# A decoder layer's three-stage pipeline on one core: the order of ScalarE's and VectorE's steps within a round

## The chip, the cores and the metric

The kernel runs on one core of one Trainium2 chip. The metric is the device time of one execution in microseconds. The profile is one profiled execution of the same program. Engines are TensorE (PE in the rows, PEld for its weight loads), VectorE (DVE), ScalarE (ACT), GpSimd (POOL) and SyncE (SP), which issues the DMAs.

## The reference

A post-layernorm decoder layer over x of shape (4, 512, 512):

```
x = layernorm(x + gated_delta_attention(x))
x = layernorm(x + wkv(x, ctx))
x = layernorm(x + routed_low_rank_ffn(x))
```

The attention takes most of the time. Cut to what matters:

```
mixed = silu(causal_conv4(x @ w_qkv));  z = x @ w_z     # q, k: 16 heads, v, z: 32 heads, of 128
q, k = l2norm(q) * 128**-0.5, l2norm(k);  beta = sigmoid(x @ w_b);  g = -exp(A_log) * softplus(x @ w_a + dt_bias)
for each token:   S = S * exp(g);  S = S + k (x) ((v - k.S) * beta);  o = q.S
og = o * silu(z);   out = (og * rsqrt(mean(og * og) + eps) * norm_w) @ w_out
```

## The kernel before, in words

The attention works on one key head (two value heads) and one chunk of 128 tokens at a time, for all four batch rows: NS = 16 heads x NC = 4 chunks = 64 steps. The recurrence within a chunk is turned into matrix work. A step passes through three stages, and a **round** r runs all three at once, on different steps: the *state* stage of step r, the *solve* stage of step r+1 (a triangular inverse), and the *ahead* stage of step r+2 (projections, convolution, gates). At every fourth round (r+3 divisible by 4: rounds 1, 5, 9, ...) the weights of the head that comes next are also split in a high and a low part (*fresh*). The engines are not started by each other except through semaphores: each engine has a list of steps for a round, written out by hand, and works it off strictly in that order. What matters of them:

- TensorE, one round: turn_kq (L333), read (L409, L415), gram (L343), project 0 (L485), delta, by_token, project 1, output, update (L453), project 2, project 3, gate 0, 1, 2 (L494), x_part 0 (L364), gate 3, y_part 0 (L378), turn (L461), x_part 1 (L367), out 0 (L473), y_part 1, out 1, join_a (L385), out 2, join_b (L393), out 3. project and gate take turns in PSUM banks 0 and 1: gate 0 waits for the "y" of project 2 (it takes the same bank), gate 2 for the "y" of project 3.
- ScalarE: **project** j copies a projection to xb (L650) and, times the last tap, to conv (L654, which counts "y"). **silu** j (L669) waits for VectorE's taps j. **lengths** (L626) squares the gated output O and sums it; it waits for both "og" of the round. **normed** (L635) scales O by ron. **turn** (L643) evicts the transposed output, **gate** (L675) the gates. **split** k (L683) writes w_hi of weight part k from w_raw. **join_a** (L580) and **join_b** (L584) evict the two last products of the inverse; **lengths_kq** (L558, L563) opens the next round.
- VectorE: **read** (L752), **gram** (small factors L762 to L770, M at L782, P at L790), **taps** 0 (L929, three instructions for each j), **base** (L800 to L832, the 16x16 inverses, on blocks of M that SyncE brings through memory as N), **output** (L880, L883: the second L883 of a round completes "og"; L888 in the first chunk of a head, where there is no state yet), **update** (L899), **factors** (L909 to L915, waits for lengths; GpSimd's ron at L1000 follows), **x_part** and **y_part** (L840 to L869), **out** b (L919, the accumulation of the output), **decays** (L736, two scans that give E, and L740), **split** k (L935, w_lo from w_raw and w_hi).
- SyncE: the two w_raw buffers are loaded twice per head; part 2 waits for w_lo 0 and part 3 for w_lo 1. The decay of step r+2 waits until decays(r+1) has run.
- GpSimd: the small powers, De (L993), and the halo copies of each projection, in the order of the projections.

Of the kernel before, what the change touches and what calls it, by code (L numbers as in the profile page):

```python
# [237 lines left out]
def attention(nc, a, t, banks, scratch, on):  # L238
# [310 lines left out]
    def scalar(act):  # L549
# [95 lines left out]
        def project(s, j):  # L645
            bank = banks[j % 2]
            xb, y = t["xb"][:, j], t["conv"][:, j]
            act.wait_ge(on["proj"], 4 * s + j + 1)
            act.wait_ge(on["halo"], 4 * s + j + 1)
            act.activation(xb[:, :, TAPS - 1:], bank[:].rearrange("p (b t) -> p b t", b=B), ACT.Copy).then_inc(on["xb"], 1)  # L650
            act.wait_ge(on["d_conv"], 16 * (s // NC + 1))
            if s:
                act.wait_ge(on["silu"], 4 * s + j - 3)
            act.activation(y, bank[:], ACT.Copy, scale=t["convw"][:, j, TAPS - 1:]).then_inc(on["y"], 1)  # L654

        def silu(s, j):
            kq, y3 = two("kq", s), t["conv"][:, j].rearrange("p (b t) -> p b t", b=B)
            act.wait_ge(on["tap"], 12 * s + 3 * j + 3)
            if j < 2:
                if s >= 2:  # L660
                    act.wait_ge(on["gram"], 2 * (s - 2) + 2)
                    if (s - 2) % NC:
                        act.wait_ge(on["QS"], 2 * (later(s - 2) + 1))
                dst = kq[:, :, 1 - j, :]
            else:
                if s:
                    act.wait_ge(on["v_turned"], 2 * (s - 1) + j - 1)
                dst = t["vT"][:, j - 2]
            act.activation(dst, y3, ACT.Silu).then_inc(on["silu"], 1)  # L669

        def gate(s, half):
            act.wait_ge(on["z"], 2 * s + half + 1)
            if s >= 2:
                act.wait_ge(on["og"], 2 * (s - 2) + 2)
            act.activation(two("sz", s)[:, 2 * half:2 * half + 2].rearrange("p b j d -> p (b j d)"), banks[half][:],  # L675
                           ACT.Silu).then_inc(on["z_read"], 1)

        def split(s, k):
            if s % NC == 0:
                if s:  # L680
                    act.wait_ge(on["z"], 2 * s)
                act.wait_ge(on[f"d_w{k % 2}"], 16 * (2 * (s // NC) + k // 2 + 1))
                act.activation(t["w_hi"][:, k], t["w_raw"][:, k % 2], ACT.Copy).then_inc(on["w_hi"], 1)  # L683

        for r in range(-3, NS):
            state, solve, ahead, fresh = r >= 0, 0 <= r + 1 < NS, 0 <= r + 2 < NS, r + 3 < NS
            if solve:
                lengths_kq(r + 1)
            if state:
                read(r)  # L690
            if ahead:
                project(r + 2, 0)
            if state:
                delta(r)
            if solve:
                by_token(r + 1)
            if ahead:
                project(r + 2, 1)
            if state:
                update(r)  # L700
            if ahead:
                silu(r + 2, 0)
                project(r + 2, 2)
            if state:
                lengths(r)
            if ahead:
                project(r + 2, 3)
                gate(r + 2, 0)
            if state:
                normed(r)  # L710
            if ahead:
                silu(r + 2, 1)
                silu(r + 2, 2)
            if state:
                turn(r)
            if ahead:
                gate(r + 2, 1)
            if fresh:
                split(r + 3, 0)
            if solve:  # L720
                join_a(r + 1)
            if ahead:
                silu(r + 2, 3)
            if fresh:
                split(r + 3, 1)
            if solve:
                join_b(r + 1)
            if fresh:
                split(r + 3, 2)
                split(r + 3, 3)  # L730

    def vector(dve):
# [101 lines left out]
        def x_part(s, n):  # L834
            x8 = blocks8(solve_bank(0))
            if n == 0:
                dve.wait_ge(on["d_Tc"], 16 * (s + 1))
            else:
                dve.wait_ge(on["Tc"], s + 1)
            dve.transpose(Uc[:], Tc[:]).then_inc(on["Uc"], 1)  # L840
            dve.wait_ge(on["X"], 2 * s + n + 1)
            if n == 0:
                op = dve.tensor_tensor(Xc[:], x8, below, ALU.mult)
            else:
                for q in (1, 3):
                    op = dve.tensor_scalar(Xc[rows(q)], x8[rows(q)], -1.0, None, ALU.mult)
            op.then_inc(on["Xc"], 1)
# [42 lines left out]
        def update(s):  # L890
            if s % NC == 0:
                return
            for half in range(2):
                dve.wait_ge(on["SD"], 2 * s + half + 1)
                dve.wait_ge(on["QS"], 2 * (later(s) + 1))
                dve.wait_ge(on["d_ends"], 16 * (s + 1))
                for i in range(4):
                    b, j = divmod(4 * half + i, HJ)
                    op = dve.scalar_tensor_tensor(out=St[:, b, j], in0=St[:, b, j], scalar=two("ends", s)[:, j, b:b + 1],  # L899
                                                  in1=banks[4 + half][:, i * C:(i + 1) * C], op0=ALU.mult, op1=ALU.add)  # L900
                op.then_inc(on["S_next"], 1)

        def factors(s):
            f = t["f"]
            dve.wait_ge(on["ss"], s + 1)
            dve.wait_ge(on["wq"], s + 1)
            if s:
                dve.wait_ge(on["ron"], s)
            dve.tensor_tensor(f[:], t["ss"][:], wq(s), ALU.mult).then_inc(on["f"], 1)  # L909
            dve.wait_ge(on["f"], 4 * s + 1)  # L910
            dve.tensor_scalar(f[:], f[:], 1.0 / DH, EPS_NORM, ALU.mult, ALU.add).then_inc(on["f"], 1)
            dve.wait_ge(on["f"], 4 * s + 2)
            dve.reciprocal(f[:], f[:]).then_inc(on["f"], 1)
            dve.wait_ge(on["f"], 4 * s + 3)
            dve.tensor_tensor(f[:], f[:], wq(s), ALU.mult).then_inc(on["f"], 1)  # L915
# [5 lines left out]
        def taps(s, j):  # L921
            xb, y3 = t["xb"][:, j], t["conv"][:, j].rearrange("p (b t) -> p b t", b=B)
            for i in range(TAPS - 1):
                n = 12 * s + 3 * j + i
                if i == 0:
                    dve.wait_ge(on["y"], 4 * s + j + 1)
                else:
                    dve.wait_ge(on["tap"], n)
                dve.scalar_tensor_tensor(out=y3, in0=xb[:, :, i:i + C], scalar=t["convw"][:, j, i:i + 1], in1=y3,  # L929
                                         op0=ALU.mult, op1=ALU.add).then_inc(on["tap"], 1)  # L930

        def split(s, k):
            if s % NC == 0:
                dve.wait_ge(on["w_hi"], 4 * (s // NC) + k + 1)
                dve.tensor_tensor(t["w_lo"][:, k], t["w_raw"][:, k % 2], t["w_hi"][:, k], ALU.subtract).then_inc(on["w_lo"], 1)  # L935

        for r in range(-3, NS):
            state, solve, ahead, fresh = r >= 0, 0 <= r + 1 < NS, 0 <= r + 2 < NS, r + 3 < NS
            if state:
                read(r)  # L940
            if solve:
                gram(r + 1)
            if ahead:
                taps(r + 2, 0)
            if solve:
                base(r + 1)
            if state:
                output(r)
                update(r)
                factors(r)  # L950
            if ahead:
                taps(r + 2, 1)
                taps(r + 2, 2)
            if solve:
                x_part(r + 1, 0)
                y_part(r + 1, 0)
                x_part(r + 1, 1)
                y_part(r + 1, 1)
            if fresh:
                split(r + 3, 0)  # L960
            if state:
                out(r, 0)
            if ahead:
                taps(r + 2, 3)
            if fresh:
                split(r + 3, 1)
            if state:
                out(r, 1)
            if ahead:
                decays(r + 2)  # L970
            if state:
                out(r, 2)
                out(r, 3)
            if fresh:
                split(r + 3, 2)
                split(r + 3, 3)

    def gpsimd(pool):
# [534 lines left out]
```

## Time and profile before

| | |
|---|---|
| median of 3 runs | 3515.45 us (3513.62 to 3515.68) |
| the profiled execution's own time | 3515.45 us, span 3513.6 us |
| TensorE busy (matmuls) | 3108.4 us, 88% of the span |
| VectorE busy | 2788.0 us, 79% |
| ScalarE busy | 1715.2 us, 49% |
| GpSimd busy | 926.4 us, 26% |
| attention rounds | from about 116 us to about 2985 us of the span |

The rows below are of three kinds. A timeline row has the start in us, the time in us, the engine, the line and operation, what it writes and reads, how many instructions were merged, and in brackets how long the engine was idle before it and what it waited for. A row of a stretch has the busy time of each engine, the granted clock of TensorE and the DMA share. Rounds are told apart by the line L333, with which TensorE starts one; rounds 5 to 8 stand for all heads.

### The profile page before, as it was taken

What the parts mean: (1) busy time and instruction counts of PE and PEld (TensorE: products, weight loads), DVE (VectorE), ACT (ScalarE), POOL (GpSimd) and SP (SyncE); (2) the same over time, 40 slices, a digit from 0 to 9 for tenths busy, and PEclk for the clock granted to TensorE, in tenths of its full rate; (3) what the DMA queues carried; (4) which work ended last, traced back from release to release, by engine and by line L of the source; (5) the groups of instructions that cost most, each with busy time, mean ns of one, the idle gap of its engine ahead of it and who ended that gap; (6) DMA issues with size and microseconds to landing.
All of it is one profiled execution on the core that took longest, in us unless ns stands there. A gap on an engine that the chain in (4) does not pass through costs nothing. (4 is left out here: it accounts for less than half of the span.)

```text
span 3513.6 us, 75469 instructions
## 1 busy us (share of the span) xinstructions
PE 3108.4 (88%) x27888; PEld 2331.0 (66%) x27888; DVE 2788.0 (79%) x6451; ACT 1715.2 (49%) x5514; POOL 926.4 (26%) x1345
## 2 busy tenths in 40 slices
PE   2799999999999999999999999999999997347888
PEld 0677777777777777777777777777777775123344
DVE  4678788878787878787878787878787875799985
ACT  3455555555555555555555555555555553222221
POOL 0122222222222222222222222222222221455540
PEclk7899999999999999999999999999999997578899
DMA  5333333332323232323332323232333320200000
GB/s 212 120 96 86 93 88 93 87 92 83 96 85 97 79 100 83 99 84 96 86 94 81 102 71 99 78 99 84 94 88 94 88 85 10 82 14 19 18 12 15
DMA packets 398221, 288.44 MB, mean 82 GB/s; under 512 B 230016, under 2 KB 361216, under 8 KB 379904
## 3 DMA queue, kind: packets, MB, share of 16 engines
q1 hardware_dynamic: 397856, 283.62, 27.0%
q8 instruction: 223, 3.65, 0.4%
q14 instruction: 142, 1.16, 0.1%
HBM read 232.84 MB, written 50.73 MB: 81 GB/s over the span
## 5 line engine op out<-in xcount | busy, mean ns | idle before, releaser
L929 DVE SCALAR_TENSOR_TENSOR conv<-xb,convw,conv 128x512 f32<-128x512 f32 x768 | 570.7, 750 | 90.5 <-ACT conv L654 72.2
L473 PE MATMUL bank<-wout,onT 128*128 128x512 f32 x1024 | 511.2, 623 | 22.0 <-issue 22.0
L485 PE MATMUL bank<-x_hi,w_hi 128*128 128x512 f32 x1024 | 431.9, 422 | 17.8 <-DVE w_lo L935 15.1
L983 POOL TENSOR_TENSOR small<-small,half 128x4 f32<-128x4 f32 x64 | 64.6, 1010 | 1361.5 <-DVE small L762 1361.5
L650 ACT ACTIVATE xb<-bank 128x512 f32<-128x512 f32 x256 | 151.9, 594 | 513.2 <-PE bank L485 303.4
L485 PE MATMUL bank<-x_hi,w_lo 128*128 128x512 f32 x1024 | 401.7, 392 | 0.0
L485 PE MATMUL bank<-x_lo,w_hi 128*128 128x512 f32 x1024 | 401.1, 392 | 0.0
L993 POOL TENSOR_SCALAR De<-Dl,small 128x128 f32<-128x128 f32 x512 | 368.0, 736 | 119.2 <-ACT Dl L607 119.2
L494 PE MATMUL bank<-w_hi,x_hi 128*128 128x256 f32 x1024 | 297.2, 290 | 11.3 <-ACT conv L654 11.3
L494 PE MATMUL bank<-w_lo,x_hi 128*128 128x256 f32 x1024 | 289.2, 282 | 0.0
L494 PE MATMUL bank<-w_hi,x_lo 128*128 128x256 f32 x1024 | 288.7, 282 | 0.0
L473 PEld LDWEIGHTS bank<-wout,onT 128*128 128x128 f32 x1024 | 175.6, 191 | 165.2 <-issue 154.1
L1013 POOL COPY halo<-xb 128x12 f32<-128x12 f32 x256 | 69.8, 273 | 697.0 <-ACT xb L650 697.0
L485 PEld LDWEIGHTS bank<-x_hi,w_hi 128*128 128x128 f32 x1024 | 193.7, 189 | 56.0 <-issue 18.4
L485 PEld LDWEIGHTS bank<-x_hi,w_lo 128*128 128x128 f32 x1024 | 193.1, 189 | 43.4
L485 PEld LDWEIGHTS bank<-x_lo,w_hi 128*128 128x128 f32 x1024 | 193.8, 189 | 38.0
L494 PEld LDWEIGHTS bank<-w_hi,x_hi 128*128 128x128 f32 x1024 | 195.1, 191 | 20.0 <-ACT conv L654 15.0
L580 ACT ACTIVATE xf<-bank 64x512 f32<-64x512 f32 x64 | 37.9, 592 | 333.5 <-PE bank L385 333.5
L494 PEld LDWEIGHTS bank<-w_lo,x_hi 128*128 128x128 f32 x1024 | 195.5, 191 | 2.5
L494 PEld LDWEIGHTS bank<-w_hi,x_lo 128*128 128x128 f32 x1024 | 195.3, 191 | 0.0
L919 DVE TENSOR_TENSOR acc<-bank,acc 128x512 f32<-128x512 f32 x256 | 170.2, 684 | 21.8 <-PE bank L473 19.8
L635 ACT ACTIVATE R<-O,ron 128x128 f32<-128x128 f32 x512 | 157.0, 389 | 49.0 <-POOL ron L1000 49.0
(205 smaller groups left out, 7147.0 us busy)
## 6 DMA issues: line engine op xcount, KB each, us to landing
x_hi<-x_hi_scratch SPq DMA_DIRECT2D x64, 1024.0 KB, 5.0
x_lo<-x_lo_scratch SPq DMA_DIRECT2D x64, 1024.0 KB, 8.3
decay<-decay_scratch SPq DMA_DIRECT2D x64, 512.0 KB, 5.5
M_scratch<-M SPq DMA_DIRECT2D x128, 256.0 KB, 2.3
w_raw<-in_w_proj SPq DMA_DIRECT2D x64, 384.0 KB, 5.1
Tc<-T_scratch SPq DMA_DIRECT2D x64, 128.0 KB, 2.4
wout<-in_w_out SPq DMA_DIRECT2D x16, 512.0 KB, 3.2
xT<-in_x_chunks SPq DMA_DIRECT2D x1, 4096.0 KB, 12.5
```

The source lines that it names most:

```text
L473: mm = pe.matmul(banks[4 + b][:], lhsT=onT[:, j, b, :], rhs=t["wout"][:, j, :], start=j == 0, stop=j == 1)
L485: mm = pe.matmul(banks[j % 2][:].rearrange("p (b t) -> p b t", b=B), lhsT=t[f"w_{p}"][:, k, j, :], rhs=t[f"x_{q}"][:, k], start=i == 0, st ...
L494: mm = pe.matmul(banks[half][:, i * 256:(i + 1) * 256], lhsT=t[f"x_{p}"][:, k, b, :], rhs=t[f"w_{q}"][:, k, 4:6, :], start=n == 0, stop=n ...
L580: act.activation(xf[hi].rearrange("p u s -> p (u s)"), solve_bank(0)[hi, :], ACT.Copy, scale=-1.0).then_inc(on["xf"], 1)
L635: op = act.activation(R[:, u // HJ, u % HJ], O[:, u // HJ, u % HJ], ACT.Copy, scale=t["ron"][:, u:u + 1])
L650: act.activation(xb[:, :, TAPS - 1:], bank[:].rearrange("p (b t) -> p b t", b=B), ACT.Copy).then_inc(on["xb"], 1)
L919: dve.tensor_tensor(t["acc"][:, b, s % NC, :], banks[4 + b][:], t["acc"][:, b, s % NC, :], ALU.add).then_inc(on["acc"], 1)
L929: dve.scalar_tensor_tensor(out=y3, in0=xb[:, :, i:i + C], scalar=t["convw"][:, j, i:i + 1], in1=y3, op0=ALU.mult, op1=ALU.add).then_inc(on ...
L983: pool.tensor_tensor(nk(s), n2(s)[:, 0:4], t["half"][:, 0:4], ALU.pow).then_inc(on["nk"], 1)
L993: op = pool.tensor_scalar(De[:, u // HJ, u % HJ], Dl[:, u // HJ, u % HJ], last(s)[:, u:u + 1], None, ALU.mult)
L1013: pool.tensor_copy(halo, xb[:, :, C:C + TAPS - 1]).then_inc(on["save"], 1)
```

## The change

Only the order of steps in two lists changes, ScalarE's and VectorE's. No step is added, removed or altered.

- ScalarE: lengths(r) moves ahead of project(r+2, 2); silu 1, silu 2 and silu 3 follow their projections more closely, with project 3 between silu 1 and silu 2, and gate 0 behind normed; split 2 moves ahead of join_b.
- VectorE: decays of a step moves from the end of one round (between out 1 and out 2) to the start of the next, ahead of read; taps 1 moves ahead of factors; taps 3 moves from behind out 0 to right behind taps 2, ahead of x_part 0; split 0 moves in between x_part 0 and y_part 0, split 1 stays between out 0 and out 1, split 2 moves to between out 1 and out 2.

```
@@ scalar @@
             if ahead:
                 silu(r + 2, 0)
-                project(r + 2, 2)
             if state:
                 lengths(r)
             if ahead:
+                project(r + 2, 2)
+                silu(r + 2, 1)
                 project(r + 2, 3)
-                gate(r + 2, 0)
+                silu(r + 2, 2)
             if state:
                 normed(r)
             if ahead:
-                silu(r + 2, 1)
-                silu(r + 2, 2)
+                gate(r + 2, 0)
+                silu(r + 2, 3)
             if state:
                 turn(r)
...
             if solve:
                 join_a(r + 1)
-            if ahead:
-                silu(r + 2, 3)
             if fresh:
                 split(r + 3, 1)
+                split(r + 3, 2)
             if solve:
                 join_b(r + 1)
             if fresh:
-                split(r + 3, 2)
                 split(r + 3, 3)
@@ vector @@
+            if solve:
+                decays(r + 1)
             if state:
                 read(r)
...
                 update(r)
+            if ahead:
+                taps(r + 2, 1)
+            if state:
                 factors(r)
             if ahead:
-                taps(r + 2, 1)
                 taps(r + 2, 2)
+                taps(r + 2, 3)
             if solve:
                 x_part(r + 1, 0)
+            if fresh:
+                split(r + 3, 0)
+            if solve:
                 y_part(r + 1, 0)
                 x_part(r + 1, 1)
                 y_part(r + 1, 1)
-            if fresh:
-                split(r + 3, 0)
             if state:
                 out(r, 0)
-            if ahead:
-                taps(r + 2, 3)
             if fresh:
                 split(r + 3, 1)
             if state:
                 out(r, 1)
-            if ahead:
-                decays(r + 2)
+            if fresh:
+                split(r + 3, 2)
             if state:
                 out(r, 2)
                 out(r, 3)
             if fresh:
-                split(r + 3, 2)
                 split(r + 3, 3)
```

## Rows read from the trace of the kernel before

**Rows 1.** One stretch of the attention: PE, PEld, DVE, ACT, POOL busy, clock, DMA.

```profile
500.00:2900.00 2400.00, 2285.95 (x22595) 1801.87 (x22594) 1943.65 (x4927) 1315.69 (x4442) 585.40 (x972) 1.00 0.31 90
```

**Rows 2.** Timeline of TensorE: the first L333 of rounds 5, 6, 7 and 8.

```profile
378.03 1.04 PE L333 MATMUL bank<-eye,kq 128*128 128x128 f32 x8
...
421.85 0.60 PE L333 MATMUL bank<-eye,kq 128*128 128x128 f32 x4
...
469.71 0.49 PE L333 MATMUL bank<-eye,kq 128*128 128x128 f32 x3
...
513.55 0.71 PE L333 MATMUL bank<-eye,kq 128*128 128x128 f32 x5
```

**Rows 3.** Timelines of VectorE, ScalarE and TensorE in round 5, around gate 0.

```profile
398.74 0.69 DVE L883 TENSOR_TENSOR O<-O,sz 128x512 f32<-128x512 f32 x1
...
402.80 0.17 DVE L909 TENSOR_TENSOR f<-ss,small 128x8 f32<-128x8 f32 x1 [1.30 <-ACT De L626]
...
400.32 0.31 ACT L626 ACTIVATE De<-O 128x128 f32<-128x128 f32 x1
...
402.67 0.58 ACT L650 ACTIVATE xb<-bank 128x512 f32<-128x512 f32 x1
403.15 0.67 ACT L654 ACTIVATE conv<-bank,convw 128x512 f32<-128x512 f32 x1
...
401.78 0.28 PE L494 MATMUL bank<-w_hi,x_hi 128*128 128x256 f32 x1
```

**Rows 4.** The same in rounds 6, 7 and 8: og, read, silu 0, gate, turn.

```profile
447.44 0.69 DVE L883 TENSOR_TENSOR O<-O,sz 128x512 f32<-128x512 f32 x1
...
457.35 1.09 PE L461 MATMUL bank<-eye,R 128*128 128x128 f32 x8
...
471.70 2.15 DVE L752 SCALAR_TENSOR_TENSOR R<-bank,small,Vn 128x128 f32<-128x128 f32 x8
...
491.01 0.69 DVE L883 TENSOR_TENSOR O<-O,sz 128x512 f32<-128x512 f32 x1
...
493.48 0.28 PE L494 MATMUL bank<-w_hi,x_hi 128*128 128x256 f32 x1
...
531.33 0.65 ACT L669 ACTIVATE kq<-conv 128x512 f32<-128x512 f32 x1
...
535.58 0.28 PE L494 MATMUL bank<-w_hi,x_hi 128*128 128x256 f32 x1
```

**Rows 5.** Round 5, TensorE and ScalarE: y_part 0, x_part 1, out 0, split 0.

```profile
408.81 0.75 PE L378 MATMUL bank<-Xc,Uc 32*32 32x32 f32 x64 [0.26 <-DVE Xc L843]
...
410.52 0.69 PE L367 MATMUL bank<-Tc,M 32*32 32x32 f32 x32
411.55 0.67 PE L473 MATMUL bank<-wout,onT 128*128 128x512 f32 x1 [0.34 <-issue]
...
411.82 0.85 ACT L683 ACTIVATE w_hi<-w_raw 128x768 fp32r<-128x768 f32 x1
```

**Rows 6.** ScalarE and VectorE from round 5's join_a to the last splits.

```profile
417.15 0.59 ACT L580 ACTIVATE xf<-bank 64x512 f32<-64x512 f32 x1 [4.48 <-PE bank L385]
...
422.11 0.96 DVE L935 TENSOR_TENSOR w_lo<-w_raw,w_hi 128x768 fp32r<-128x768 f32 x1 [1.43 <-ACT w_hi L683]
...
426.31 0.84 ACT L683 ACTIVATE w_hi<-w_raw 128x768 fp32r<-128x768 f32 x1 [2.88 <-DMA w_raw<-in_w_proj]
...
427.23 1.81 DVE L935 TENSOR_TENSOR w_lo<-w_raw,w_hi 128x768 fp32r<-128x768 f32 x2
```

**Rows 7.** VectorE in round 5: taps 3, then the two scans of decays.

```profile
418.36 2.32 DVE L929 SCALAR_TENSOR_TENSOR conv<-xb,convw,conv 128x512 f32<-128x512 f32 x3
...
423.59 2.33 DVE L736 TENSOR_TENSOR_SCAN E<-decay,eye 128x512 f32<-128x512 f32 x2
```

**Rows 8.** Round -1: TensorE's idle time before a projection, and the stretch after it.

```profile
123.87 0.47 PE L485 MATMUL bank<-x_hi,w_hi 128*128 128x512 f32 x1 [2.73 <-issue]
...
125.00:128.00 3.00, 3.00 (x9) 2.32 (x8) 0.00 (x0) 0.00 (x0) 0.00 (x0) 0.50 0.30 44
```

More of the change, by code:

```diff
@@ L702, in scalar @@
                 silu(r + 2, 0)
-                project(r + 2, 2)
             if state:
@@ L706, in scalar @@
             if ahead:
+                project(r + 2, 2)
+                silu(r + 2, 1)
                 project(r + 2, 3)
-                gate(r + 2, 0)
+                silu(r + 2, 2)
             if state:
@@ L711, in scalar @@
             if ahead:
-                silu(r + 2, 1)
-                silu(r + 2, 2)
+                gate(r + 2, 0)
+                silu(r + 2, 3)
             if state:
@@ L721, in scalar @@
                 join_a(r + 1)
-            if ahead:
-                silu(r + 2, 3)
             if fresh:
                 split(r + 3, 1)
+                split(r + 3, 2)
             if solve:
@@ L728, in scalar @@
             if fresh:
-                split(r + 3, 2)
                 split(r + 3, 3)
@@ L938, in vector @@
             state, solve, ahead, fresh = r >= 0, 0 <= r + 1 < NS, 0 <= r + 2 < NS, r + 3 < NS
+            if solve:
+                decays(r + 1)
             if state:
@@ L949, in vector @@
                 update(r)
+            if ahead:
+                taps(r + 2, 1)
+            if state:
                 factors(r)
             if ahead:
-                taps(r + 2, 1)
                 taps(r + 2, 2)
+                taps(r + 2, 3)
             if solve:
                 x_part(r + 1, 0)
+            if fresh:
+                split(r + 3, 0)
+            if solve:
                 y_part(r + 1, 0)
@@ L958, in vector @@
                 y_part(r + 1, 1)
-            if fresh:
-                split(r + 3, 0)
             if state:
                 out(r, 0)
-            if ahead:
-                taps(r + 2, 3)
             if fresh:
@@ L968, in vector @@
                 out(r, 1)
-            if ahead:
-                decays(r + 2)
+            if fresh:
+                split(r + 3, 2)
             if state:
@@ L974, in vector @@
             if fresh:
-                split(r + 3, 2)
                 split(r + 3, 3)
```

## The prediction

> **What bounds the kernel now.** Read first the row of the long stretch of the attention stage [rows 1]: TensorE is busy 2285.95 of 2400 us, VectorE 1943.65, ScalarE 1315.69. TensorE sets the pace, and all its idle time there is 114 us, 2.1 us for each of some 54 rounds of 44.4 us. VectorE and ScalarE have slack on average. So work saved on VectorE or ScalarE buys nothing by itself; the question is whether the new order makes TensorE wait more or less. Next read where a round starts on TensorE (the line L333) [rows 2]: rounds 5, 6 and 7 take 43.82, 47.86 and 43.84 us. With h = 4, this pattern repeats for every head, 15 times: a round r = 4k+1 in which the next head's weights are split, a long round after it, and two plain ones. Last read, for each kind of round, when TensorE starts its first gate matmul (L494) and what ScalarE and VectorE are doing then [rows 3, 4].
>
> **Part 1: lengths(r) ahead of project(r+2, 2) on ScalarE.** TensorE's gate(r+2, 0) waits until ScalarE has evicted project 2 (the third "y"). Now ScalarE does that eviction first and lengths after it. In the new order lengths comes first, and lengths waits for VectorE's second "og" (L883). In round 5, og ends at 398.74 + 0.69 = 399.43; lengths (eight squares) takes from 400.32 to 402.67 = 2.35 us; an eviction (L650 and L654) takes 402.67 to 403.82 = 1.15 us [rows 3]. So the third y ends 3.6 us after og (0.1 us for two hand-overs included), and TensorE, which reaches the gate at 401.78 now, must wait for it.
>
> og itself comes later, because **decays** now stands before read and gram at the start of the round. Decays costs two scans, 2.33 us, and two small copies, an estimated 0.2 [rows 7]. It used to stand before the last two accumulations of the round before and delayed them; VectorE started read 1.99 us into round 7 (471.70 - 469.71). In the new order I estimate that the last accumulation ends 0.95 us in (TensorE's last output projection of a round ends as the next round's L333 starts), decays at 3.5, and that read starts 1.5 us later than now. This 1.5 is the upper bound for M, for N's round trip through memory, for base and for og, which follow each other; the lower bound is 0, if M waits as long for TensorE's gram. I take the middle, 0.75. SyncE's load of the next decay waits for the same scans, but it is queued behind N's transfers, which wait for M, later than the scans: that queue does not notice.
>
> Gate start by kind of round, relative to the L333 of the round:
> Round 5: og 21.40 + 0.75 + 3.6 = 25.75 against 23.75, so 2.0 us later.
> Round 7: og 491.70 - 469.71 = 21.99, + 0.75 + 3.6 = 26.35 against 23.77, so 2.6 later [rows 4].
> Round 8 has no og to wait for (its state is new): lengths can follow silu 0, which ends at 531.98, and the third y ends 3.5 later, at 535.5; TensorE arrives at 535.58 [rows 4]. Nothing lost.
> Behind the gate, VectorE has to finish taps 1, 2 and 3 before x_part(0); three taps more are 2.32 us [rows 7], but the wait of 1.30 us for lengths ahead of factors goes, because taps 1 fills it [rows 3]. That is +1.0 and the 0.75, so +1.8 for x_part(0), about TensorE's own delay less the 0.26 us which it now waits for Xc [rows 5]. The delay that is passed on is 1.8 in round 5 and 2.4 in round 7. After it nothing makes it good: from x_part(1) to the round's end TensorE runs with no idle time but 0.34 us. Taps 3 and decays leave the end of the round, but there they only delay accumulations and silu 3, which nobody waits for in a plain round: worth nothing.
>
> **Part 2: split(r+3, 0) ahead of y_part(0) on VectorE, round 5 only.** It waits for ScalarE's w_hi 0, which stays behind turn and gate 1: 411.82 + 0.85 = 412.67 now, while TensorE starts x_part(1) (L367), which needs y_part(0)'s sum in Tc, at 410.52 [rows 5]. With the 1.8 of part 1: w_hi 0 at 414.45, w_lo 0 (0.96 [rows 6]) at 415.45, Tc (an estimated 0.5) at 415.95, and x_part(1) starts there, 5.45 us later than now. TensorE has only the transposes of turn in between, and they already fill that place now: it idles 5.45 - 1.8 = 3.6 us. What comes back is the 0.34 us of idle time ahead of out 0 (L473). Round 5 grows by 5.1 us.
>
> **Part 3: the later splits, round 6.** Now w_lo 1 ends at 423.07, its buffer's reload lets w_hi 3 start at 426.31 (3.24 us), and VectorE is free of splits at 429.04, which is 7.19 us into round 6 [rows 6]. In the new order w_lo 1 waits for w_hi 1 (0.83 to 0.85), which comes right after join_a's xf: 417.15 + 0.59 + 5.1 = 422.85, w_hi 1 at 423.7, w_lo 1 at 424.65. Hence w_hi 3 ends at 428.75 and w_lo 3 at 429.75, and round 6 starts at 421.85 + 5.1 = 426.95: VectorE is free 2.8 us into it, decays takes it to 5.4, so M and og come 1.8 us earlier than now: og at 26.28 - 1.8 = 24.5 (now 447.44 + 0.69 - 421.85 = 26.28 [rows 4]), third y and gate at 28.1. Now turn (L461) starts at 457.35, 35.50 into the round [rows 4]. From 28.1 the same work (408.81 - 401.78 - 0.26 = 6.8 us in round 5 from gate to y_part(0), and an estimated 0.7 more [rows 3, 5]) brings turn to 35.6, and VectorE's taps to about 35.7: round 6 grows by 0.2 us. What the earlier splits bring (1.8 us at VectorE) is eaten by the gate's new wait.
>
> **Sum without the clock.** 5.1 + 0.2 + 2.4 + 0 = 7.7 us per head, times 15 = 115.5; round 61 has part 1 alone (1.8) and round 62 the later decays (0.9): 118 us.
>
> **The clock.** Two gaps per head are long for TensorE: 3.6 us before x_part(1) in round 5, and in round 6 from its arrival at about 24.3 to 28.1, 3.8 us. (Round 7's 23.77 and half a microsecond for its later M give the 24.3.) The only like gap in a working stretch of the trace is one of 2.73 us in front of the first projection of round -1. After it the granted clock stood at 0.50 from 125 on (1.2 of 2.4 GHz) for at least 3 us, I take 3.2 [rows 8], and half of that is lost work: 1.6 us. The gaps that make up the long stretch's 114 us left the clock at 1.00 [rows 1]. I count both gaps as drops: 3.2 x 15 = 48 us. Round 7's gap of 2.6 us is short of the row's; it stays out of the sum (24 us more if it drops too). If no gap drops it, 48 less.
>
> The Trainium skill, "TensorE: Matmul & The Clock Gate", section "HAM oscillation", says the same of waits between bursts of matmuls: the clock falls in them and the next burst begins slow. By that rule the 48 us belong in the sum; by the rows of the long stretch alone (no drop seen) they would not, and the sum would be 118.
>
> The profiled execution took 3515.45 us (span 3513.6), which is also the median of the three runs. 118 + 48 = 166: **3681 us**.
>
> **Rivals.**
> *No loss of clock*: mechanism as above, all gaps at full clock: 3633. For it: each gap is a single one and busy matmuls stand on both sides. Against: the row after 2.73 us.
> *The collision of part 2 is hidden* (ScalarE reaches w_hi 0 early): then round 5 loses 1.8 only, and without a drop the sum is 15 x (1.8 + 0.2 + 2.4) = 66: 3582. Against: w_hi 0 ends 2 us after x_part(1) starts now, and nothing moves it up.
> *Faster*: the earlier splits are what counts. If the third y came before TensorE arrives at the gate (lengths' 2.35 us would have to be hidden), round 6 would start clean and cost what round 7 costs: 4.0 us less, 15 times, 60 us: 3455. It decides if og comes 2 us or more earlier than now in rounds 5 and 7; decays at the start speaks against it.
> *No measurable change*: TensorE has room to take up the waits. The Trainium skill, "Perfetto Trace Analysis", says that matmul busy time is a bad metric and that the weight-load share is a good one. By that rule 75% of the stretch is used and a quarter of it is room. As a mechanism of this kernel: weight loads take 1801.87 of the 2400 us, matmuls 2285.95 [rows 1], and a wait would have to be made good by matmuls that then run closer together. Against: they run as close as TensorE takes them already. 3515.
>
> **Chances.** Forecast 0.48; no loss of clock 0.30; part 2 hidden or part 1 smaller 0.08; faster 0.09; no change 0.05. A change of 0.2% (7 us) is about what a measurement of this kernel can tell from none. Slower 0.86, within 0.05, faster 0.09. The range takes in the first two cases, most of the third, and round 7's drop with longer cold stretches: 3595 to 3760.
>
> **What would show it.** Right: TensorE waits at L494 for ScalarE's L654, about 2 us in rounds 4k+1, 3.8 in 4k+2, 2.6 in 4k+3; a wait of about 3.6 us at L367 for VectorE's L854, behind w_hi and w_lo, once per head; rounds of 49, 48, 46 and 42 us, more where the clock reads 0.50. Wrong: og earlier than 21 us into plain rounds, lengths ending before TensorE arrives, or w_hi 0 done before x_part(0) ends.

## The result and the profile after

The changed kernel takes 3700.72 us (median of 4 runs, 3694.45 to 3714.76) against 3515.56 us of the kernel before: ratio 1.0533, 95% interval 1.0500 to 1.0566, 185 us slower. The forecast was 3681, with a range of 3595 to 3760.

The first place to look is where TensorE waits. These are TensorE's waits in the kernel after, from 400 to 2900 us of the span (engine, line and what it waited for: us in total, times, longest):

```profile
PE bank L494 <- ACT conv L654: 130.1, 53, 4.7
PE bank L367 <- DVE Tc L853: 45.0, 13, 3.5
PE bank L343 <- ACT junk L563: 16.7, 13, 1.3
PE bank L473 <- issue: 13.4, 39, 0.3
```

The same view of the kernel before, from 400 to 2700 us, which is about the same number of rounds (some 52):

```profile
PE bank L378 <- DVE Xc L843: 23.5, 52, 0.9
PE bank L415 <- DVE acc L919: 21.3, 13, 1.6
PE bank L343 <- ACT junk L563: 18.5, 15, 1.3
...
PE bank L494 <- ACT conv L654: 9.1, 14, 1.5
```

Two new waits have come: of gate 0 for project 2's eviction, in almost every round, and of x_part 1 for Tc, once per head. The old wait for the accumulation (L415) has gone, since decays no longer stands ahead of the last two accumulations; it is gone in e7 too, which moves only decays. The old wait for Xc has gone as well, probably because TensorE now comes to y_part 0 later. (ScalarE's list is one line shorter after, so VectorE's line numbers are one lower: L853 is L854 of before.)

The long stretch, after, answers to [rows 1]:

```profile
500.00:2900.00 2400.00, 2194.46 (x21270) 1732.62 (x21268) 1836.58 (x4622) 1234.27 (x4175) 531.50 (x917) 0.97 0.29 84
```

TensorE's idle time has gone from 114 to 206 us in 2400, and the granted clock from 1.00 to 0.97. Fewer instructions fit in the same time on every engine, so the busy shares of all of them fall: no engine got more work.

Round 5 of the kernel after; og, lengths and the third y on VectorE and ScalarE, then gate 0 on TensorE. These answer to [rows 3]; the round starts at 390.82:

```profile
412.97 0.69 DVE L882 TENSOR_TENSOR O<-O,sz 128x512 f32<-128x512 f32 x1
...
413.69 0.31 ACT L626 ACTIVATE De<-O 128x128 f32<-128x128 f32 x1 [3.48 <-DVE O L882]
...
416.05 0.57 ACT L650 ACTIVATE xb<-bank 128x512 f32<-128x512 f32 x1
416.52 0.67 ACT L654 ACTIVATE conv<-bank,convw 128x512 f32<-128x512 f32 x1
...
417.24 0.39 PE L494 MATMUL bank<-w_hi,x_hi 128*128 128x256 f32 x1 [3.06 <-ACT conv L654]
```

ScalarE stands idle for 3.48 us until og is there, although project 2 lay ready in its bank; then come lengths (2.36 us) and the eviction (1.14 us), and TensorE starts 3.58 us after og's end, where 3.6 was forecast. The bracket of a waiting instruction names who released it; who was late is found one step back, at ScalarE's own bracket, which names og.

One step further back, in VectorE's list of the same round, stand M and the first instruction of base, which needs N, the blocks of M that SyncE brings through memory:

```profile
396.94 2.16 DVE L781 SCALAR_TENSOR_TENSOR M<-bank,small,E 128x128 f32<-128x128 f32 x8
...
404.86 0.17 DVE L799 TENSOR_SCALAR T<-N 64x8 f32<-64x8 f32 x1 [1.50 <-DMA N<-M_scratch]
```

M starts 6.12 us into the round (396.94 - 390.82), against 5.40 before (383.43 - 378.03): 0.7 us later. N then takes 5.76 us from M's end to base, against 5.03 before (390.62 - 385.59). So og ends 22.84 us into round 5, 1.44 us later than before (21.40). In round 7 M is late by the same 0.7 us, but N takes 5.23 us against 5.58, and og is only 0.2 us late.

The same round at the split, answering to [rows 5]:

```profile
425.54 0.75 PE L378 MATMUL bank<-Xc,Uc 32*32 32x32 f32 x64
426.22 1.09 PE L461 MATMUL bank<-eye,R 128*128 128x128 f32 x8
430.78 0.69 PE L367 MATMUL bank<-Tc,M 32*32 32x32 f32 x32 [3.46 <-DVE Tc L853]
431.40 3.44 PE L473 MATMUL bank<-wout,onT 128*128 128x512 f32 x4
...
428.55 0.85 ACT L683 ACTIVATE w_hi<-w_raw 128x768 fp32r<-128x768 f32 x1
...
429.43 0.96 DVE L934 TENSOR_TENSOR w_lo<-w_raw,w_hi 128x768 fp32r<-128x768 f32 x1 [4.98 <-ACT w_hi L683]
430.31 0.41 DVE L853 TENSOR_TENSOR Tc<-Tc,bank 128x256 f32<-128x256 f32 x1
```

VectorE waits 4.98 us in front of w_lo 0 with Tc's sum queued behind it; TensorE waits 3.46. The four matmuls of out 0 then take 3.44 us instead of the 1.96 they took in the kernel before: the clock has fallen. These two stretches show it, the first behind the wait at the split, the second behind round 6's wait at gate 0 (the granted clock is the third value from the end):

```profile
431.00:436.00 5.00, 5.00 (x67) 2.37 (x62) 1.94 (x6) 0.00 (x0) 0.00 (x0) 0.66 0.48 193
471.00:479.00 8.00, 7.81 (x103) 7.64 (x104) 6.51 (x14) 5.80 (x15) 2.06 (x4) 0.68 0.01 0
```

Mean length of a round by its kind, from the starts of L333 between rounds 5 and 59 (13 or 14 of each); the last column is the sum of a head:

| kernel | 4k+1 | 4k+2 | 4k+3 | 4k | head |
|---|---|---|---|---|---|
| before | 43.95 | 48.29 | 44.00 | 41.94 | 178.2 |
| after | 51.41 | 49.58 | 46.59 | 42.72 | 190.3 |
| e4, TensorE kept busy | 49.07 | 48.12 | 45.80 | 42.46 | 185.5 |
| e5, VectorE's list only | 51.52 | 49.76 | 46.23 | 42.12 | 189.6 |
| e6, ScalarE's order only | 46.26 | 50.94 | 46.21 | 43.43 | 186.8 |
| e7, decays first only | 44.43 | 49.75 | 44.52 | 42.16 | 180.9 |
| e8, split 0 early only | 49.37 | 47.04 | 43.96 | 42.22 | 182.6 |
| e9, e5 with taps 3 back | 50.82 | 49.29 | 44.91 | 41.61 | 186.6 |
| e10, splits early | 44.16 | 46.01 | 44.19 | 42.01 | 176.4 |

12.1 us per head, 15 times, is 182 of the 185 us: nearly everything lies in the attention rounds.

### The profile page after: what moved, and what is told of

Same layout as the page of the kernel before. It is cut to its first block and busy times, and to the rows that moved or that the text cites. A ratio compares the mean times of both kernels' runs of the same rounds, so it can differ in the third digit from the quotient of the medians.

```text
span 3697.6 us, 75469 instructions
## 1 busy us (share of the span) xinstructions
PE 3171.6 (86%) x27888; PEld 2381.9 (64%) x27888; DVE 2802.7 (76%) x6451; ACT 1711.3 (46%) x5514; POOL 903.5 (24%) x1345
## 5 line engine op out<-in xcount | busy, mean ns | idle before, releaser
L473 PE MATMUL bank<-wout,onT 128*128 128x512 f32 x1024 | 533.5, 646 | 17.0 <-issue 17.0
L494 PE MATMUL bank<-w_hi,x_hi 128*128 128x256 f32 x1024 | 323.2, 316 | 151.4 <-ACT conv L654 151.4
L995 POOL TENSOR_SCALAR De<-Dl,small 128x128 f32<-128x128 f32 x512 | 356.5, 714 | 118.1 <-ACT Dl L607 118.1
L494 PEld LDWEIGHTS bank<-w_hi,x_hi 128*128 128x128 f32 x1024 | 216.3, 211 | 180.4 <-ACT conv L654 177.7
L494 PE MATMUL bank<-w_lo,x_hi 128*128 128x256 f32 x1024 | 309.6, 302 | 0.0
L494 PE MATMUL bank<-w_hi,x_lo 128*128 128x256 f32 x1024 | 308.8, 302 | 0.0
L1015 POOL COPY halo<-xb 128x12 f32<-128x12 f32 x256 | 97.3, 380 | 781.6 <-ACT xb L650 781.6
L626 ACT ACTIVATE De<-O 128x128 f32<-128x128 f32 x512 | 150.8, 297 | 225.7 <-DVE O L882 207.9
L494 PEld LDWEIGHTS bank<-w_lo,x_hi 128*128 128x128 f32 x1024 | 216.9, 212 | 0.1
L494 PEld LDWEIGHTS bank<-w_hi,x_lo 128*128 128x128 f32 x1024 | 216.7, 212 | 0.0
```

Of the source, the lines that this page charges most:

```text
L473: mm = pe.matmul(banks[4 + b][:], lhsT=onT[:, j, b, :], rhs=t["wout"][:, j, :], start=j == 0, stop=j == 1)
L494: mm = pe.matmul(banks[half][:, i * 256:(i + 1) * 256], lhsT=t[f"x_{p}"][:, k, b, :], rhs=t[f"w_{q}"][:, k, 4:6, :], start=n == 0, stop=n ...
L626: op = act.activation(De[:, u // HJ, u % HJ], O[:, u // HJ, u % HJ], ACT.Square, accum_out=t["ss"][:, u:u + 1])
L995: op = pool.tensor_scalar(De[:, u // HJ, u % HJ], Dl[:, u // HJ, u % HJ], last(s)[:, u:u + 1], None, ALU.mult)
L1015: pool.tensor_copy(halo, xb[:, :, C:C + TAPS - 1]).then_inc(on["save"], 1)
```

## The experiments

The kernel before was measured again beside each group of runs: 3513.45 us beside e1 to e4, 3511.54 beside e5 to e8, 3520.14 beside e9 to e12. Ratios, and costs given against the kernel before, are against the value of the same group.

**e1: project 2 back ahead of lengths, rest as changed.**

```
                 silu(r + 2, 0)
+                project(r + 2, 2)
             if state:
                 lengths(r)
             if ahead:
-                project(r + 2, 2)
                 silu(r + 2, 1)
```

> The changed kernel with ScalarE's project(r+2, 2) put back ahead of lengths(r); everything else as changed. Theory A (the prediction's): the wait at gate 0 goes, but VectorE's list (decays first, taps 3 ahead of x_part 0) holds x_part 0 back nearly as long, so y_part 0 waits for it instead. Rounds 4k+1 and 4k+3 lose only the clock's part; TensorE's wait moves from L494 to L378; time about 3650 us. Rival B (ScalarE's order is the only cause of part 1, VectorE has slack): y_part 0 does not wait, each head gets back about 1.8 + 2.4 us and the clock's part, time about 3600 us or less. The wait of 3.5 us at L367 stays in both.

Measured: 3684.04 us, ratio to before 1.0477 (1.0440 to 1.0513). Both expectations missed. The wait did not go to y_part 0, it stayed at the same line:

```profile
PE bank L494 <- ACT conv L654: 105.4, 40, 4.2
PE bank L367 <- DVE Tc L853: 48.4, 14, 3.5
...
PE bank L378 <- DVE Xc L842: 3.3, 13, 0.3
```

It is gate 2's now, not gate 0's: in the changed ScalarE list project 3 is behind silu 1, which waits for VectorE's taps 1, which is behind update. In round 5 of this run ScalarE stands idle in front of silu 1, and project 3 follows it:

```profile
419.89 0.63 ACT L669 ACTIVATE kq<-conv 128x512 f32<-128x512 f32 x1 [1.85 <-DVE conv L928]
420.42 0.58 ACT L650 ACTIVATE xb<-bank 128x512 f32<-128x512 f32 x1
```

Neither the prediction nor the expectation had looked at this chain.

**e2: split 0 back behind y_part 1, rest as changed.**

```
                 x_part(r + 1, 0)
-            if fresh:
-                split(r + 3, 0)
-            if solve:
                 y_part(r + 1, 0)
                 x_part(r + 1, 1)
                 y_part(r + 1, 1)
+            if fresh:
+                split(r + 3, 0)
```

> The changed kernel with VectorE's split(r+3, 0) put back behind y_part 1; everything else as changed. Theory A: the wait of 3.5 us at L367 goes, and with it the slow matmuls that follow it (out 0 took 3.44 us there instead of 1.96): about 5.5 us in each of 15 rounds 4k+1, 80 us in all, time about 3620 us; the waits at gate 0 stay as they are. Rival C (w_lo 1, the reload and w_hi 3 come later and the loss returns in round 4k+2): the rounds 4k+1 shrink but 4k+2 grow by as much, time within 20 us of 3700.

Measured: 3633.74 us, ratio 1.0337 (1.0306 to 1.0367): 67 us less than the changed kernel, 80 expected. The wait at L367 is gone; rounds 4k+1 shrink from 51.41 to 47.10 us, rounds 4k+2 grow from 49.58 to 50.28. A small part comes back as the rival said; most of it stays gained.

**e3: e1, and taps 3 and silu 3 back in their old places.**

```
                 taps(r + 2, 2)
-                taps(r + 2, 3)
...
                 out(r, 0)
+            if ahead:
+                taps(r + 2, 3)
```

(VectorE. ScalarE has project 2 as in e1, and silu 3 behind join_a again.)

> As e1, and also taps 3 (VectorE) and silu 3 (ScalarE) put back behind out 0 and join_a. Theory A: both chains to y_part 0 are now free, so part 1 is gone but for the later decays (0.75 us in VectorE's chain), rounds 4k+3 take about 44.2 us, and what is left is part 2: 3.6 us and its clock, 15 times, time about 3590 us. Rival: if decays at the start of the round is the real cost of part 1, rounds 4k+3 stay above 45.5 us.

Measured: 3700.65 us, ratio 1.0549 (1.0512 to 1.0586), 17 us more than e1 where theory A had 3590. TensorE waits 105.1 us at L494 for the chain that e1 uncovered, so this run can't tell what taps 3 costs; that is tried in e9. Rounds 4k+3 take 45.9 us, over the 45.5 which the rival named as its sign, but decays moved by itself (e7) leaves them at 44.5, so the rival does not follow. Why the run is slower than e1 was not followed up.

**e4: TensorE kept busy in its waits.**

```
+            if j == 3 and s > 2:
+                for _ in range((0, 2, 3, 2)[(s - 2) % NC]):
+                    pe.matmul(banks[1][:], lhsT=eye, rhs=t["eye4"][:].rearrange("p b s -> p (b s)"), start=True, stop=True)
...
                 turn(r)
+            if r > 0 and r % NC == 1 and r + 3 < NS:
+                for _ in range(3):
+                    pe.matmul(solve_bank(0)[:], lhsT=eye, rhs=t["eye4"][:].rearrange("p b s -> p (b s)"), start=True, stop=True)
             if solve:
                 x_part(r + 1, 1)
```

> The changed kernel with idle time of TensorE filled: ahead of project 3 two matmuls of the identity with four identities (three in rounds 4k+2, none in 4k), about 1 us each, and three of them ahead of x_part 1 in the rounds with splits; their output is overwritten. The waits themselves are untouched. Theory A with the clock's part (48 us forecast; the measured time leaves 185 - 118 = 67 us for it): the granted clock stays at 1.00 in the attention and the time falls by 40 to 65 us, to about 3645 us. Rival (the clock costs nothing, the mechanism alone is larger than worked out): no fall, or some us more for the added work.

Measured: 3621.12 us, ratio 1.0310 (1.0282 to 1.0337): 80 us less, from adding matmuls whose output is thrown away. The long stretch:

```profile
500.00:2900.00 2400.00, 2304.59 (x22034) 1779.90 (x22033) 1879.40 (x4726) 1261.07 (x4272) 541.56 (x927) 1.00 0.29 86
```

The clock is back at 1.00. So about 80 us of the 185 are the clock's, and some 105 are the waits themselves. 80 us is 15 more than the most that theory A had (65). The added matmuls may have cost a little where they did not fit in a gap. The granted clock gives nearly the same split in another way. Its mean over the whole span is 0.956 before, 0.938 after and 0.960 in e4, so the clock withheld 4.4% of 3513.6 us (155 us), 6.2% of 3697.6 us (229 us) and 4.0% of 3618.2 us (145 us): 75 us more after than before, and 84 us more than in e4.

**e5: VectorE's list as changed, ScalarE's as before.** The edit puts back the whole ScalarE part of the diff.

> ScalarE's whole list as before, VectorE's whole list as changed. e1 left project 3 behind silu 1, which is behind taps 1, so the wait went from gate 0 to gate 2; here neither is behind. Theory A (the loss of part 1 in plain rounds is ScalarE's order, but VectorE's chain is nearly as late): the waits at L494 go or are under 0.3 us, y_part 0 waits 1.5 to 2 us for Xc (L378), rounds 4k+3 stay near 46 us, part 2 stays, time about 3645 us. Rival B (VectorE's list costs nothing but part 2): rounds 4k+3 back at 44 us, time about 3590 us.

Measured: 3700.33 us, ratio 1.0554 (1.0521 to 1.0588): the same time as the changed kernel, within the intervals, and no wait at gate 0 (those left at L494 are gate 2's, most of them in rounds 4k+2, as in the kernel before):

```profile
PE bank L378 <- DVE Xc L843: 90.5, 53, 2.6
PE bank L367 <- DVE Tc L854: 47.5, 14, 3.5
PE bank L494 <- ACT conv L654: 19.4, 19, 1.7
```

The wait is where theory A had it (y_part 0 waits for x_part 0; that taps 3 is the cause is what e9 tries); the time is 55 us more than its 3645: the rounds 4k+1 and 4k+2 did not shrink.

**e6: ScalarE's front as changed, VectorE's list as before.**

```
                 silu(r + 2, 0)
-                project(r + 2, 2)
             if state:
                 lengths(r)
             if ahead:
+                project(r + 2, 2)
+                silu(r + 2, 1)
                 project(r + 2, 3)
-                gate(r + 2, 0)
+                silu(r + 2, 2)
             if state:
                 normed(r)
             if ahead:
-                silu(r + 2, 1)
-                silu(r + 2, 2)
+                gate(r + 2, 0)
```

> The kernel before with only ScalarE's front changed: lengths ahead of project 2, then silu 1, project 3, silu 2, normed, gate 0 as in the changed kernel; silu 3 and the splits stay in their old places, VectorE's list as before. Theory A: TensorE waits at gate 0 for og + 3.6 us (1.3 us in rounds 4k+1, 1.9 in 4k+3, over 3 in 4k+2) and again at gate 2, since taps 1 is behind factors on VectorE; about 8 us per head and some clock, time about 3650 us. Rival (the gates' wait needs the later decays): under 1 us per plain round, time under 3570 us.

Measured: 3649.64 us, ratio 1.0395 (1.0364 to 1.0425), as theory A had it. Waits at L494: 116.6 us in 93 times, over some 52 rounds, so gate 0 and gate 2 both wait. This order costs 138 us without any later decays.

**e7: decays moved to the start of the next round, rest as before.**

```
+            if solve:
+                decays(r + 1)
             if state:
                 read(r)
...
                 out(r, 1)
-            if ahead:
-                decays(r + 2)
             if state:
                 out(r, 2)
```

> The kernel before with only decays moved from the end of a round to the start of the next. Theory A: plain rounds hardly change (+0 to 0.4 us each), since lengths waits for the eviction of project 2 as long as for og; rounds 4k+2 grow by about 1.7 us, since decays now follows the last split; time about 3545 us. Rival (og, later by 0.75 us or more, is what every round hangs on): all rounds grow by 0.75 us, time about 3565 us. Rival (nothing): 3515 us.

Measured: 3553.75 us, ratio 1.0118 (1.0096 to 1.0141): 42 us, between theory A's 30 and the rival's 50. The rounds speak for theory A: 4k+2 take 1.5 us more (1.7 expected), the others 0.2 to 0.5 (the rival had 0.75 in all).

**e8: split 0 between x_part 0 and y_part 0, rest as before.** The edit is e2's, the other way round, made in the kernel before.

> The kernel before with only VectorE's split 0 moved between x_part 0 and y_part 0. Theory A: part 2 by itself: x_part 1 waits 3.5 us at L367 in rounds 4k+1, the clock then costs 1.5 to 2 us, and w_lo 1 comes about 0.9 us earlier for the next round; about 4 us per head, time about 3575 us. Rival C (the loss comes back in round 4k+2 as an earlier reload): time within 15 us of before.

Measured: 3575.35 us, ratio 1.0176 (1.0153 to 1.0198), as expected. Rounds 4k+1 grow by 5.4 us, rounds 4k+2 shrink by 1.25. Here too TensorE waits for Tc:

```profile
PE bank L367 <- DVE Tc L854: 48.4, 14, 3.5
```

**e9: e5 with taps 3 back behind out 0.**

> As e5 (VectorE's list as changed, ScalarE's as before), with taps 3 put back behind out 0. Theory A: the wait of y_part 0 for Xc (90.5 us in e5) is taps 3's 2.3 us ahead of x_part 0; it falls to under 25 us, rounds 4k+3 take about 44.5 us as in e7, part 2 stays; about 2 us per plain round and some clock, time about 3620 us. Rival (the later decays set x_part 0, or taps 1 ahead of factors delays normed): the wait stays over 60 us or moves to turn (L461), time above 3660 us.

Measured: 3643.52 us, ratio 1.0356 (1.0341 to 1.0371): 57 us less than e5, or 65 if each is taken against the kernel before of its own group (189 and 123 us). 3620 was expected.

```profile
PE bank L367 <- DVE Tc L854: 49.9, 14, 3.6
PE bank L461 <- ACT R L635: 39.7, 41, 1.1
PE bank L343 <- ACT junk L563: 36.4, 24, 3.0
PE bank L494 <- ACT conv L654: 23.0, 26, 1.8
...
PE bank L378 <- DVE Xc L843: 11.9, 30, 0.4
```

The wait for Xc falls from 90.5 to 11.9 us, so it was taps 3, and rounds 4k+3 come down to 44.9 us (44.5 expected). But a part of the rival holds as well: with taps 1 ahead of factors, ron comes later and the transposes of turn (L461) wait 39.7 us for normed.

**e10: only the splits moved, to where nothing waits for them.**

```
                 x_part(r + 1, 1)
+            if fresh:
+                split(r + 3, 0)
+            if solve:
                 y_part(r + 1, 1)
             if fresh:
-                split(r + 3, 0)
+                split(r + 3, 1)
...
                 taps(r + 2, 3)
             if fresh:
-                split(r + 3, 1)
+                split(r + 3, 2)
```

(VectorE. In rounds with splits decays is behind out 3; ScalarE has split 1 ahead of join_a and split 2 behind it.)

> The kernel before with only the splits moved, to places where nothing on TensorE's path waits for them: VectorE's split 0 between x_part 1 and y_part 1 (w_hi 0 is written by then), split 1 behind y_part 1, split 2 behind taps 3, and in rounds with splits decays behind out 3; ScalarE's split 1 ahead of join_a, split 2 behind it. Theory A: the reload for w_hi 3 is asked for 4 to 5 us earlier, TensorE's 1.6 us wait for the accumulation and 2.5 us for gram go in rounds 4k+2, whose rest is then set by og at about 24.6: 1.6 to 2.5 us less per head, time about 3485 us. Rival (rounds 4k+2 are long for another reason, og's own chain in the first round after a new head's weights): no change, 3513 us.

Measured: 3486.22 us against 3520.14, ratio 0.9900 (0.9885 to 0.9915): 1.0% faster than the kernel before, as theory A had it. Rounds 4k+2 fall from 48.29 to 46.01 us, the others stay within 0.25 us.

**e11: e10 with decays left in place.**

> As e10, with decays left between out 1 and out 2 also in rounds with splits. Theory A: TensorE waits 1.6 us for the accumulation (L415) in rounds 4k+2 as before, but gate 0 still comes before og's chain lets gate 2 and x_part 0 go on, so at most 1 us per head is lost against e10: 3485 to 3500 us. Rival (the accumulation is what counts): 25 us slower than e10.

Measured: 3483.92 us, ratio 0.9897 (0.9883 to 0.9911), the same as e10. TensorE's wait for the accumulation is 8.8 us in all; moving decays is not needed.

**e12: e10 with taps 1 ahead of factors.**

> As e10, with taps 1 ahead of factors on VectorE, as in the changed kernel. Theory A: VectorE's wait for lengths (1.3 us) is filled and y_part 0 no longer waits for Xc (0.26 us per plain round, 0.9 in 4k+2), but factors and ron come 0.9 us later and normed becomes just late for turn: within 10 us of e10. Rival (only the wait is filled): 15 to 25 us faster than e10.

Measured: 3485.59 us, ratio 0.9904 (0.9890 to 0.9918), the same as e10: the wait for Xc falls from 28.5 to 5.6 us, and 21.2 us of waiting for normed at L461 take its place.

## Why the prediction came out as it did

The forecast was 20 us short of the measured time. The place of each large wait was right; two terms of the sum were mis-sized in opposite directions, the clock by 32 us too little and the waits themselves by some 13 too much, so that the total is as close as it is partly by luck.

**Part 1, gate 0: its place is confirmed, its price on average.** The third y ends 3.6 us after og, gate 0 starts 26.42, 27.84 and 25.81 us into rounds 5, 6 and 7 where 25.75, 28.1 and 26.35 were worked out, and decays holds VectorE's read back to 3.36 us into round 5 (394.18 - 390.82; 3.5 forecast). The forecast's waits of 2, 3.8 and 2.6 us are 3.06, 3.83 and 1.66 in those rounds; over all heads they average 2.6, 4.0 and 2.3, but from one head to the next those of rounds 4k+1 and 4k+3 lie anywhere between 1.65 and 4.55 us. What is steady is M, 0.7 us late: read is 1.4 us late, but before M had waited 0.59 us for TensorE's gram, and that wait is gone. What varies is N's way through memory behind M, 4.7 to 7.2 us from M's end to base. The forecast's 0.75 us for og was the middle between two bounds and not worked out; that og is late by about 1.0 us on average in rounds 4k+1 and 0.6 in 4k+3 puts it near by luck.

**Part 1, what else holds the round: incomplete.** The text named VectorE's chain to x_part 0 as about as late as gate 0, and e5 shows it: without any wait at gate 0 the time is the same. It did not see the third chain, taps 1 to silu 1 to project 3 to gate 2, which e1 ran into. The three stand side by side: ScalarE's order alone costs 138 us, VectorE's list alone 189 (of which split 0 alone is 64 by e8, and taps 3 57 to 65 by e9), both lists together 185. So the costs of the two lists don't add up to that of the change, and undoing one edit of part 1 gives little back (e1: 17 us). Split 0, which ends in a wait of its own, does give its price back (e2).

**Part 1, round 8: missed.** Nothing lost, said the text; rounds 4k take 0.8 us more, 12 us over all heads. Gate 0 waits 0.20 us in round 8, but that round is among the best of its kind: the others wait up to 2.17 us.

**Part 2: confirmed.** The wait is 3.46 us, 3.6 forecast; alone it costs 64 us (e8), and undoing it gives 67 (e2), the clock's part included.

**Part 3: confirmed.** The last w_lo ends 2.8 us into round 6 (446.19 - 443.35), as worked out, and og comes at 24.3 us (24.5). The gate's wait eats the gain: rounds 4k+2 are 1.3 us longer with the clock's part in it, and 0.2 shorter without it (e4), where 0.2 longer was forecast. With split 0 early and ScalarE's order as before (e8), they are 1.25 us shorter.

**The sum without the clock: 118 us forecast, about 105 by e4.** The rounds of e4 take 49.07, 48.12, 45.80 and 42.46 us, against the forecast's 49, 48, 46 and 42. Rounds 4k+3 grew by 2.6 with the clock's part in it, and by 1.8 without (e4), where 2.4 was forecast: in most of them N came back sooner than it did in round 7 of the kernel before, from which the forecast was made.

**The clock: the most mis-sized term.** 48 us were forecast, from two drops per head of 1.6 us; e4 measures 80. A drop costs about what was said: the stretch from gate 0 to x_part 0 takes 4.50 us without one and 5.99 with one (32.41 - 26.42 in round 5). In round 6 it took 6.67 us. But there are more drops: 42 instead of 30. All 15 waits of 3.46 us in front of x_part 1 are followed by one, and 27 waits at gate 0 are: all 15 in rounds 4k+2, six of 15 in rounds 4k+1 and six in rounds 4k+3. The forecast left these last two kinds out, since their waits were worked out at 2.0 and 2.6 us, shorter than the gap of 2.73 us that it went by; a part of them came out longer. That gap of [rows 8] was not a lone one either: TensorE had waited 1.85 us for ScalarE at 118.98, less than 5 us before. The rival "no loss of clock" (3633) is refuted by e4 and by the granted clock.

**The other rivals.** That the collision of part 2 is hidden is refuted by its wait of 3.46 us; "faster" and "no change" fall by the result. Yet the idea in "faster" was half right: the splits can be had earlier with profit, not where the change put them. In e10 the list of TensorE's waits has none left that a split is behind, and 34 us are gained.

## What to carry to other kernels

When lists are strictly ordered, look at what an early step has to wait for before asking how long it takes: lengths takes 2.4 us, but it put ScalarE to sleep for 3.5 us with TensorE's bank full behind it. Put the eviction that frees the pacing engine ahead of anything that waits on a third engine, and put work that nobody waits for where its input is ready and where the list would wait anyway (e10), not just one step earlier. And when several late chains end at one point, undo them together or one by one from the good kernel's side; from the slow side each is hidden by the others.

## What the runs showed of the hardware

In the kernel after, 32 waits of TensorE at gate 0 of up to 2.17 us were followed by matmuls at full clock. Of 30 waits from 2.85 to 4.70 us, 27 were followed by a stretch at a lower granted clock that made the gates 1.5 to 2.5 us longer, and three (2.86, 3.06 and 3.40 us) were not. No wait between 2.17 and 2.85 us stands there. The granted clock of such stretches mixes the two levels, 1.2 and 2.4 GHz. The four runs of the changed kernel lie 20 us apart, and their mean granted clock goes from 0.938 in the fastest to 0.932 in the slowest; those of e4, whose clock stays at 1.00 in the long stretch, lie 2 us apart. But e10's six lie 17 us apart at a clock of 1.00 in the long stretch, so the clock there does not explain every spread, and the rest stays open.

The Trainium skill, "TensorE: Matmul & The Clock Gate", section "HAM oscillation", warns of re-throttling by waits between bursts of matmuls. These traces agree, with 27 of the 30 longer waits above. e4 puts a price on it: filling the gaps with matmuls of no use made the kernel 80 us faster.
